# A transformer tower: probabilities times values in column strips, and the weight loads set between the embedding's gathers

**Trace summary.** The page is one execution under the profiler, slowest core; times in us unless marked ns, Lnnn a source line. Parts: engine busy times, 40 slices in busy tenths (PEclk is TensorE's granted clock), DMA queues, the critical chain, the costliest instruction groups (busy, mean ns, idle before and its releaser), DMA issues. The chain is left out here.

```text
span 1200.4 us, 25439 instructions
## 1 busy us (share of the span) xinstructions
PE 1081.2 (90%) x7530; PEld 1006.8 (84%) x7531; DVE 674.3 (56%) x1883; ACT 565.9 (47%) x1952; POOL 291.4 (24%) x571
## 2 busy tenths in 40 slices
PE   0788999983899999489999999999999999968998
PEld 0555998873899999489999999999999999957998
DVE  1532687853411121257766676677766677656765
ACT  0220233321333444156565766666666667556552
POOL 3821457642600000235411121221121121010000
PEclk9995899965999999899999999999999999979999
DMA  8412800006111111001100000000000000000001
GB/s 246 129 52 81 283 8 23 23 26 195 44 40 40 42 39 36 27 27 34 34 2 1 0 0 1 0 0 0 0 0 0 0 0 1 2 1 14 27 26 40
DMA packets 33141, 46.36 MB, mean 39 GB/s; under 512 B 4911, under 2 KB 27914, under 8 KB 32318
## 3 DMA queue, kind: packets, MB, share of 16 engines
q1 hardware_dynamic: 22286, 32.01, 8.8%
q0 software_dynamic: 4608, 9.44, 2.7%
q10 hardware_dynamic: 6192, 4.23, 1.1%
HBM read 27.83 MB, written 14.75 MB: 35 GB/s over the span
## 5 line engine op out<-in xcount | busy, mean ns | idle before, releaser
L1149 ACT ACTIVATE wz_a<-bank,attend_free 128x128 f32<-128x128 f32 x512 | 181.4, 367 | 183.3 <-DVE attend_free L1190 181.7
L1115 PE MATMUL bank<-attend_free,wz_a 128*128 128x96 f32 x1024 | 124.2, 275 | 1.5 <-DVE keep L1264 1.5
L1115 PEld LDWEIGHTS bank<-attend_free,wz_a 128*128 128x128 f32 x1024 | 120.5, 193 | 1.7 <-DVE keep L1260 1.6
L1190 DVE TENSOR_REDUCE attend_free<-bank 128x4 f32<-128x512 f32 x128 | 87.4, 689 | 47.2 <-PE bank L1076 45.0
L1086 PE MATMUL bank<-tokens_turned,wz_high_and_b 128*128 128x256 f32 x384 | 108.2, 282 | 0.7 <-ACT tokens_turned L1167 0.7
L1088 PE MATMUL bank<-tokens_turned,wz_low 128*128 128x256 f32 x384 | 108.7, 283 | 0.0
L1087 PE MATMUL bank<-tokens_turned,wz_high_and_b 128*128 128x256 f32 x384 | 108.1, 282 | 0.0
L1089 PE MATMUL bank<-tokens_turned,wz_high_and_b 128*128 128x256 f32 x384 | 107.9, 281 | 0.0
L1090 PE MATMUL bank<-tokens_turned,wz_high_and_b 128*128 128x256 f32 x384 | 107.4, 280 | 0.0
L1149 ACT ACTIVATION_READ_ACCUMULATOR wz_a<-bank,attend_free 128x1 f32 x512 | 104.1, 203 | 0.0
L865 PE MATMUL bank<-turned 128*128 128x128 f32 x468 | 94.0, 283 | 6.6 <-issue 4.6
(11 more groups left out here) (289 smaller groups left out, 2929.6 us busy)
## 6 DMA issues: line engine op xcount, KB each, us to landing
wide<-in_w_e SPq DMA_DIRECT2D x4, 1152.0 KB
sorted_x<-wide SPq DMA_DIRECT2D x1, 3744.0 KB, 14.0
turned<-sorted_x SPq DMA_DIRECT2D x39, 96.0 KB, 1.9
sorted_y<-turned ACTq DMA_DIRECT2D x39, 96.0 KB, 1.6
wide<-in_w_e SPq DMA_DIRECT2D x4, 768.0 KB
out<-forward_free SPq DMA_DIRECT2D x32, 96.0 KB, 1.6
keep<-rows SPq DMA_DIRECT2D x8, 378.0 KB
wz_a<-in_wz SPq DMA_DIRECT2D x1, 1632.0 KB, 8.6
```

The costliest lines, as they stand in the source:

```text
L1115: mm = pe.matmul(bank[5][:, 0:96], probs[:, 1 - par, i, :], vz[:, 1 - par, 96 * i:96 * i + 96], start=(i == 0), stop=(i == 2 * HP - 1))
L1149: ins = act.activation(probs[:, par, a, :], bank[i][:, S * p:S * (p + 1)], ACT.Exp, bias=neg[:, par, a:a + 1], accum_out=sums[:, par, a:a ...
L1190: dve.tensor_reduce(neg[:, par, HP * odd:HP * (odd + 1)], bank[odd][:, :].rearrange("p (a b) -> p a b", a=HP), X, ALU.max, negate=True).th ...
```

**Old kernel.**

- median of three runs: 1202.55 us
- the profiled execution, its own time: 1202.22 us
- its span in the trace: 1200.4 us
- TensorE busy, matmuls: 1081.2 us (90%)
- VectorE busy: 674.3 us (56%)
- ScalarE busy: 565.9 us (47%)
- mean granted TensorE clock, share of full speed: 0.945
- first score matmul of substeps c = 2, 3, 0, 1 in the steady part: at 707.26, 716.15, 724.75, 732.73 us

**Reference program.**

```python
def _L0_tok_ref(input_ids, wte, W_proj, ln_w, ln_b, W_val, W_out, trace0):
    tok = wte[input_ids]                                   # 32 x 128 rows of 192 numbers
    Q = _ln(tok, ln_w, ln_b) @ W_proj.T
    V = tok @ W_val.T
    ...

def _L1_attn_ref(e_s, Wqk, Wvk):                           # 16 heads, 12 outputs a head
    qe = jnp.einsum('bsd,hed->bhse', e_s, Wqk)
    scores = jnp.einsum('bqd,bhkd->bhqk', e_s, qe)
    ak = jax.nn.softmax(scores, axis=2)
    ws = jnp.einsum('bhqk,bkd->bhqd', ak, e_s)
    hk = jnp.einsum('bhqd,hod->bhqo', ws, Wvk)
    return jnp.transpose(hk, (0, 2, 1, 3)).reshape(Bq, Q, Hh * O)
```

**Patch.** Probabilities times values is turned round: the stationary operand is a head's values, 12 columns padded to 32, and the moving one its probabilities. The eight results of 32x128 go to four strips of 32 partitions, two blocks wide, in bank 7. ScalarE copies that to SBUF, and TensorE transposes it back with two transposes one substep later (n-2), from where VectorE adds it to H. What follows from H (second layer norm, its transposes, the router) moves one substep later, those transposes move to bank 6, and the pipeline drains for one more substep. Each scaling of the values is one instruction of VectorE instead of two.

In the embedding the 15 weight loads are issued one at a time after every second landed gather, from the third sequence on, and the store of zeros comes after the last gather; it is waited for at the end of the next block.

```diff
 HT = HG * S
+QUAD = 32
...
+    FIRST_LOAD = SEQS // 2 - len(k.fold_loads)
...
-            sp.wait_ge(k.started, 3)
-            sp.dma_start(k.sorted_x[EXPERTS * ROOM:, :].rearrange("(t p) d -> p t d", p=P),
-                         zeros.unsqueeze(1).to_broadcast([P, TILES, D])).then_inc(k.zero_filled, 16)
-            for dst, src in k.fold_loads:
-                sp.dma_start(dst, src).then_inc(k.fold_in, 16)
-
             for s in range(SEQS):
                 sp.wait_ge(tok_dma[s % 4], 16 * (s // 4 + 1))
                 sp.sem_inc(landed, 1)
                 g = s // GS
+                if s % 2 == 0 and s // 2 - FIRST_LOAD in range(len(k.fold_loads)):
+                    dst, src = k.fold_loads[s // 2 - FIRST_LOAD]
+                    sp.dma_start(dst, src).then_inc(k.fold_in, 16)
                 if s % GS == GS - 1:
                     sp.dma_start(tok2[0:S - 2, GS * g:GS * (g + 1), :], tok[2:S, GS * g:GS * (g + 1), :]
                                  ).then_inc(shift_dma[g % 2], 16)
                 if s % GS == GS - 1 and g >= 1:
                     sp.wait_ge(shift_dma[(g - 1) % 2], 16 * ((g - 1) // 2 + 1))
                     sp.sem_inc(shifted, GS)
+            sp.wait_ge(k.started, 3)
+            sp.dma_start(k.sorted_x[EXPERTS * ROOM:, :].rearrange("(t p) d -> p t d", p=P),
+                         zeros.unsqueeze(1).to_broadcast([P, TILES, D])).then_inc(k.zero_filled, 16)
             sp.wait_ge(shift_dma[(GROUPS - 1) % 2], 16 * ((GROUPS - 1) // 2 + 1))
             sp.sem_inc(shifted, GS)
-            sp.wait_ge(k.zero_filled, 16)
...
                 sp.dma_start(dst, src).then_inc(k.small_in, 16)
+            sp.wait_ge(k.zero_filled, 16)
...
-    vz = w.take(2, 876)
+    vz = w.take(2, 2 * HP, QUAD)
+    ot = w.take(2, 2, P)
...
-    y_dma = [sem(f"yg_dma{i}") for i in range(SEQS // 4 + 1)]
-    y_part = lambda q: q // 2 if q < 4 else q // 4 + 1
-    y_all = lambda i: 16 * (2 if i < 2 else 4)
+    y_dma = [sem(f"yg_dma{i}") for i in range(4)]
+    y_part = lambda q: q // 2 if q < 4 else min(q // 4 + 1, 3)
+    y_all = lambda i: 16 * (2, 2, 4, SEQS - 8)[i]
...
-        for n in range(N - C, N + 5):
+        for n in range(N - C, N + 6):
...
                 if q is not None:
                     pe.wait_ge(split, 2 * q + 2)
                     wait(pe, t3_out, q)
+                    wait(pe, t4_out, 2 * seqs_until(g, c - 6))
                     for i in range(4):
                         mm = pe.transpose(bank[6][:, S * i:S * (i + 1)],
                                           e3s[:, r % 2, i // 2, P * (i % 2):P * (i % 2) + P], k.ident)
                     mm.then_inc(t3_in, 1)
-                q, r = seq_behind(g, c, 3)
+                q, r = seq_behind(g, c, 4)
                 if q is not None:
                     pe.wait_ge(ln4[4], q + 1)
                     wait(pe, t4_out, 2 * q)
-                    pe.transpose(bank[7][:, 0:S], e4[:, r % 2, 0:DA], k.ident)
-                    pe.transpose(bank[7][0:DB, S:2 * S], e4[:, r % 2, DA:D], k.ident).then_inc(t4_in, 1)
-
-                wait(pe, added, min(n - 1, N) if isinstance(n, int) else n - 1)
-                wait(pe, vk_out, seqs_until(g, c + 2))
-                wait(pe, r_out, seqs_until(g, c - 6))
+                    wait(pe, t3_out, seqs_until(g, c + 4))
+                    pe.transpose(bank[6][:, 0:S], e4[:, r % 2, 0:DA], k.ident)
+                    pe.transpose(bank[6][0:DB, S:2 * S], e4[:, r % 2, DA:D], k.ident).then_inc(t4_in, 1)
+
                 if on(n - 1):
-                    pe.wait_ge(vz_out, 2 * n)
+                    pe.wait_ge(vz_out, n)
                     for odd in range(2):
                         pe.wait_ge(exped[odd], n)
+                    wait(pe, ot_out, n - 1)
                     for i in range(2 * HP):
-                        mm = pe.matmul(bank[5][:, 0:96], probs[:, 1 - par, i, :], vz[:, 1 - par, 96 * i:96 * i + 96],
-                                       start=(i == 0), stop=(i == 2 * HP - 1))
+                        at = QUAD * (i % 4)
+                        mm = pe.matmul(bank[7][at:at + QUAD, P * (i // 4):P * (i // 4 + 1)], vz[:, 1 - par, i, :],
+                                       probs[:, 1 - par, i, :], start=True, stop=True)
                     mm.then_inc(pv_in, 1)
-                q, r = seq_behind(g, c, 4)
+
+                wait(pe, added, min(n - 2, N) if isinstance(n, int) else n - 2)
+                wait(pe, vk_out, seqs_until(g, c + 2))
+                wait(pe, r_out, seqs_until(g, c - 7))
+                if on(n - 2):
+                    pe.wait_ge(ot_out, n - 1)
+                    for b in range(2):
+                        mm = pe.transpose(bank[5][:, P * b:P * (b + 1)], ot[:, par, b, :], k.ident)
+                    mm.then_inc(back_in, 1)
+                q, r = seq_behind(g, c, 5)
                 if q is not None:
                     pe.wait_ge(t4_out, 2 * q + 2)
-                    pe.matmul(bank[5][:, 288:288 + RD], e4t[:, r % 2, 0, :], k.rdw[:, 0, :],
+                    pe.matmul(bank[5][:, 448:448 + RD], e4t[:, r % 2, 0, :], k.rdw[:, 0, :],
                               start=True, stop=False)
-                    pe.matmul(bank[5][:, 288:288 + RD], e4t[0:DB1, r % 2, 1, :], k.rdw[0:DB1, 1, :],
+                    pe.matmul(bank[5][:, 448:448 + RD], e4t[0:DB1, r % 2, 1, :], k.rdw[0:DB1, 1, :],
                               start=False, stop=True).then_inc(r_in, 1)
                 q, r = seq_ahead(g, c, 4)
                 if q is not None:
                     e, cc = et[:, r // HG], slice(S * (r % HG), S * (r % HG + 1))
-                    o = bank[5][:, 96:96 + D]
+                    o = bank[5][:, 256:256 + D]
                     pe.matmul(o, e[:, AH, cc], wz[:, 0, VALUES], start=True, stop=False)
                     pe.matmul(o, e[:, AL, cc], wz[:, 0, VALUES], start=False, stop=False)
                     pe.matmul(o, e[:, AH, cc], wz_low[:, VALUES], start=False, stop=False)
...
                     wait(act, s_in[1], n - j)
                     act.copy(et[:, r // HG, :, S * j:S * (j + 1)],
                              bank[6][:, :].rearrange("p (a b) -> p a b", a=4)).then_inc(t3_out, 1)
-                q, r = seq_behind(g, c, 3)
+                q, r = seq_behind(g, c, 4)
                 if q is not None:
                     act.wait_ge(t4_in, q + 1)
                     wait(act, e4_kept, 2 * q)
-                    act.copy(e4t[:, r % 2, 0, :], bank[7][:, 0:S]).then_inc(t4_out, 1)
-                    act.copy(e4t[0:DB, r % 2, 1, :], bank[7][0:DB, S:2 * S]).then_inc(t4_out, 1)
+                    act.copy(e4t[:, r % 2, 0, :], bank[6][:, 0:S]).then_inc(t4_out, 1)
+                    act.copy(e4t[0:DB, r % 2, 1, :], bank[6][0:DB, S:2 * S]).then_inc(t4_out, 1)
+                if on(n - 1):
+                    act.wait_ge(pv_in, n)
+                    wait(act, back_in, n - 2)
+                    act.copy(ot[:, 1 - par, :, :], bank[7][:, 0:2 * P].rearrange("p (a b) -> p a b", a=2)
+                             ).then_inc(ot_out, 1)

         @block.vector
         def _(dve):
-            dve.memset(vz[:, 0, :], 0.0).then_inc(vz_set, 1)
-            dve.memset(vz[:, 1, :], 0.0).then_inc(vz_set, 1)
+            dve.memset(vz[:, 0, :, :], 0.0).then_inc(vz_set, 1)
+            dve.memset(vz[:, 1, :, :], 0.0).then_inc(vz_set, 1)
             for r in range(2):
                 dve.memset(e4t[DB:DB1, r, 1, :], 1.0).then_inc(ones_set, 1)
             dve.wait_ge(vz_set, 2)
...

                     dve.tensor_scalar(e3[:, r % 2, D:2 * P], H[:, q, DA:D], mv[:, 0, r, 0:1], rs[:, 0, r, :],
                                       ALU.subtract, ALU.mult).then_inc(ln3[4], 1)
-                q, r = seq_behind(g, c, 2)
+                q, r = seq_behind(g, c, 3)
                 if q is not None:
                     dve.wait_ge(ln4[3], q + 1)
                     wait(dve, t4_in, q - 1)
...
                     dve.wait_ge(recip, n + 1)
                     wait(dve, vk_out, q + 1)
                     wait(dve, pv_in, n - 1)
-                    for odd in range(2):
-
-                        at = (HP * odd) * 96 + HO * odd
-                        o = vz[:, par, at:at + 480].rearrange("p (a b) -> p a b", a=HP)[:, :, 0:HO]
-                        v = vk[:, HG * (c // 4) + j, 96 * half:96 * half + 96].rearrange("p (a b) -> p a b", a=HP)
-                        dve.tensor_tensor(o, v[:, :, HO * odd:HO * (odd + 1)],
-                                          rec[:, par, HP * odd:HP * (odd + 1)].unsqueeze(2).to_broadcast(
-                                              [P, HP, HO]), ALU.mult).then_inc(vz_out, 1)
-
-                wait(dve, pv_in, min(n, N) if isinstance(n, int) else n)
+                    v = vk[:, HG * (c // 4) + j, 96 * half:96 * half + 96]
+                    dve.tensor_tensor(vz[:, par, :, 0:HO].rearrange("p (a b) o -> p a b o", a=2),
```

(29 more changed lines are left out.)

**Effect.** The kernel now needs 3.1% less time.

The kernel after takes 1162.37 us (median of four runs, 1159.83 to 1164.41), against 1199.55 us before (median of three; a fourth run at 1833.95 us was a disturbed one and is left out). The ratio is 0.9687, 95% interval 0.9657 to 0.9717: about 37.5 us less.

A forecast was written before the change was run, and what follows sets the result against it. Dense TensorE and a nearly as long VectorE-ScalarE loop bound the attention. From 1202.5 us, 20 (about 21 less 1 for the drain) and the embedding's 13 come off: 1169 us, range 1138 to 1187 us.

The forecast's parts named there:

- The estimate of the product, 0.6 us, and of the transposes, 0.3 us: Attention on TensorE: four strips side by side 0.6 us, two transposes back 0.3 us, gaining about 1.0 us a substep.
- a loop over VectorE and ScalarE, nearly as long as TensorE's work, lets through only part: Attention, c = 1: about 8.1 of 8.26 us run VectorE to ScalarE to VectorE, unchanged, so TensorE's gain arrives only partly.
- The step that was mis-sized: Attention: saves 0.1 us in c = 0, 0.2 in c = 1, 0.5 each in c = 2 and c = 3.
- the loop bound c = 1 before the change: Attention, c = 1 substep: the VectorE and ScalarE loop takes about 8.1 of 8.26 us, so it is tight already.
- ScalarE's copy of the result fits where it idles: Attention: one ScalarE copy of about 0.4 us goes behind the exponentials, where ScalarE has 2.29 us of idle time.
- The embedding, 13 us: Embedding: the fifth gather no longer stands 14.01 us behind SyncE's loads; about 13 us come off.
- The additional substep of the drain, 1 us: End of the attention: the pipeline's additional drain substep costs 1 us, taken off the attention's 21 us.
- the sum: Whole kernel: 1202.5 us less 20 for the attention and 13 for the embedding, giving 1169 us.
- The other side: Attention: strips run serially, transposes add 0.2 us, ScalarE's copy 0.35 a substep; about 1225 us; slower by over 2%: 0.03.

**Why the prediction was right, and which terms were off.**

The prediction was 1169 us (1138 to 1187); measured were 1162.4 us. Its mechanism held: the product gets short on TensorE, a loop over two other engines lets only part of that through, and the fifth gather starts 13.6 us earlier (21.56 to 7.94 us). One term was too small. In what follows a substep is eight heads of one sequence, the time from its first score matmul to the next one's, and c is its place in a group of four, of which the attention has 16. The score weights z are made by TensorE, and ScalarE and VectorE bring them to SBUF as a high and a low part; the scores after a c = 1 or c = 3 substep need the z made in it.

**The main cause.** Before, TensorE set the attention's pace: it was idle for 1.1 us of 380 us in the steady part. The column strips cut the 16 instructions of probabilities times values from 1.75 to 0.57 us, at the price of 0.28 us for two transposes. The attention's part alone takes the kernel from 1201.3 to 1174.4 us. With the same instructions all sent to one strip, in 48 of the 64 substeps, they took 1.86 us and the kernel 1203.4 us, so the gain is that of strips running side by side. VectorE's scaling in one instruction instead of two is in that kernel too and brought nothing there; what it gives once the loop of the other engines sets the pace was not measured by itself. The Trainium skill, TensorE: Matmul & The Clock Gate, Part 3: Packing small matmuls, says that small matmuls whose outputs lie in different strips of 32 partitions run concurrently, and measures 2.38 times for three such tiles of 512 columns. This case agrees, with 1.86 / 0.57 = 3.3 times for four strips of 128 float32 columns.

**The estimate of the product, 0.6 us, and of the transposes, 0.3 us:** right, 0.57 and 0.28, so this product costs TensorE 0.9 us less in a substep, where 1.0 was said. All of TensorE's work together fell a little less. In two kernels in which TensorE nowhere waits, four substeps take 33.8 us (before, with half of the exponentials left out) and 35.5 us (after, with one strip); with four strips the latter would be 4 x 1.29 us less, 30.4 us. That is 3.4 us in four, 0.85 in one, and an estimated 54 us over 64.

**That a loop over VectorE and ScalarE, nearly as long as TensorE's work, lets through only part:** right, and shown. Of those 54 us the attention gave 25.9 in the trace of after, and 28.6 in the kernel with the attention's part alone; the 2.7 us between them are two drops of the granted clock to half. With seven of the eight heads' products left out in the kernel after, it took 1158.8 us, four substeps went from 32.0 to 31.9 us, and TensorE's waits rose from 14.0 to 23.6 us. With half of the exponentials left out, the kernel after fell by 8 us to 1154.3, and four substeps to 31.2 us. So after the change the way from the maxima through ScalarE's exponentials and casts to VectorE's low part of z ends last. In the c = 1 substep the scores stood idle for 0.94 us until it was through.

**The step that was mis-sized: 1.3 us saved in four substeps, 21 us in all.** It measured 2.0 us (34.0 to 32.0), and 26 us in all. The prediction counted the product alone; the later schedule also moved other work of TensorE from one substep to another. By starts in the two traces:

- c = 2, put at 0.5 us, gained 1.3 (8.89 to 7.6): the whole gain of the product, and the router's two matmuls, about 0.4 us, are gone from it.
- c = 0, put at 0.1, gained 0.3 (7.97 to 7.65): the product's gain less the router's matmuls, which came in, with no idle time left.
- c = 1, put at 0.2, gained nearly nothing (8.37 / 8.65 to 8.41 / 8.54). Two transposes of the second layer norm, 0.2 us, left it too, but it waits for the loop.
- c = 3, put at 0.5, gained 0.3 (8.60 to 8.31): those two transposes came in, and it waits about 0.3 us for z.

The scores that follow a c = 0 or a c = 2 substep do not wait for fresh z, since it was finished a substep or more before, so there TensorE took all of its gain. The prediction had the loop hold back c = 0 and c = 1; it holds back c = 1 and c = 3. In c = 1 the loop even began later: VectorE's work behind z ends at 967.90 us, and the maxima start 1.71 us behind the first scores (966.19), before 1.44 us (698.89 to 700.33).

**That the loop bound c = 1 before the change:** nearly. With half of the exponentials left out, the kernel before took 1198.6 us, ratio 0.9968, and c = 1 went from 8.37 / 8.65 to 8.27 us, the rest not at all. So the loop cost 0.1 to 0.4 us in this one substep, and TensorE set the rest. The prediction read 8.26 us for that substep; the true lengths are 8.37 and 8.65, in turn.

**ScalarE's copy of the result fits where it idles:** right. It took 0.4 us, and the idle time ahead of the exponentials fell from 183.3 to 140.5 us.

**The embedding, 13 us:** nearly right, with 11.8 us in a kernel with that part alone. The wait of 14.0 us at the fifth gather is gone, but the last shifted copy followed the last gather 4.8 us later instead of 2.8. This took back 2 us. The weight loads now stand among the last gathers, and the delay goes with them: it is 4.6 to 5.7 us in all five kernels traced that have them there, and 2.7 to 2.8 us in all three that issue them first. How they delay it was not tested.

**The additional substep of the drain, 1 us:** open. From the last scores to the end it is 1.6 us more in the two traces (148.2 to 149.8). From the last scores to the first matmul of the next block it was 19.6 us before, 20.4 with the attention's part alone and 21.4 in after; but the granted clock falls to half in this stretch, and earlier in some kernels than in others, so 0.7 to 1.8 us hold both effects.

**What the sum left out:** the work between the embedding and the attention took 411.7 us before and 410.3 after. Nothing there was meant to change, and it took 408.1 and 410.0 us in the kernels with one part alone, so this 1.5 us is scatter and no gain.

**The other side,** strips that run one after another, with 0.2 us for the transposes and 0.35 us for ScalarE's copy in each substep, about 1225 us in all, did not come. With all products sent to one strip in 48 of the 64 substeps the kernel took 1203 us, and four substeps were 1.5 us longer than before, 0.39 us each and not 0.55. TensorE had no idle time there, so ScalarE's copy stays off the path even then.

**What to carry to other kernels.**

When a product has few output columns and a wide stationary operand, turn it round, so that the small side is stationary and the outputs fall in different strips of 32 partitions. Here it paid only as strips; in one strip the turned form was slower than the old one (35.5 against 34.0 us for four substeps). Before counting such a gain, look at what the removed work was hiding: here it stood between the making of z and its use. Once TensorE is short of filler, the gap of 2.0 to 2.4 us through two other engines is the next limit, and of a further 0.9 us saved on TensorE only 0.14 arrived. And when a change moves other work to a later step, count that work too, step by step.

**What the hardware showed that was not expected.**

Four instructions to four strips start within 0.02 us, and the next four 0.11 us later; in one strip each stands 0.11 us behind the one before. So a set of four takes the time of one. In total the 16 instructions took 0.57 us, 0.036 us each, against 1.86 us, 0.116 us each.

With a quarter of the weight columns (32 for 128) and a third more moving columns (128 for 96), 16 instructions in one strip took 1.86 us instead of 1.75. So the smaller weight load gave no gain that shows; as both sizes changed, no run separates them.

SyncE's issue of a load can take long behind a large transfer. Before, issuing the first two weight loads behind the store of 3744 KB of zeros took 11.07 us. Spread between gathers each of these two took 0.33 to 0.53 us. In the kernel after, the two loads that follow the same store took 3.84 us, where they had taken 0.78 us before. Little of that shows: from the last shifted copy to the first expert weight load it is 44.6 us, where it was 44.2.

The granted clock dropped to half for short stretches within the attention in some executions and not in others. Two such drops cost 2.7 us in the trace of after, a tenth of what the attention gained.
